# A graph-polynomial kernel on one core: x W^T behind the products of zeros, and four loads reordered

## The chip, the cores and the metric

The kernel runs on one core of a Trainium2 chip. The metric is the device time of one execution in microseconds; of several runs the median is given. The core's engines run side by side, each through its own list of instructions, and meet at semaphores: TensorE (products), VectorE, ScalarE, GpSimd (elementwise work, reductions, gathers) and SyncE (starts DMAs). ScalarE and GpSimd can start DMAs too.

## What is computed

A is a 1354 x 1354 adjacency matrix, x is 1354 x 64. Cut to what matters:

```python
S = laplacian(A)                       # A * d[:,None] * d[None,:], d = 1/sqrt(row sums)
P = I + S*t[0] + (S @ S)*t[1]          # t = sigmoid(theta)
P = laplacian(P)
P = P * (rank of each entry in its row < 4)
y = x + (P @ x) @ W.T + b
out = layernorm(y)                     # over the 64 columns
```

Keeping four entries in each row makes the last product a gather of four rows of x W^T, weighted and added up. So x W^T is needed in DRAM before the first gather, and the large product S @ S is what TensorE spends its time on.

## The kernel before

**Tiles.** The rows of A are cut into T = 11 tiles m (the last has 74 rows), and the sum over k into K = 12 blocks. Each operand is split into a high half and a low half of a 32-bit number, so that one product is three: high by high (`at_hi`, `b_hi`), low by high (`at_lo`, `b_hi`) and high by low (`at_hi`, `b_lo`). `at` is the transposed tile of A, scaled by its rows' sums and a gate; `b` is the block of A's rows. An output tile is 1354 columns wide and is computed in three chunks of at most 512 columns, one per PSUM bank.

**The first two tiles are computed while A arrives.** For k from 0 on, ScalarE makes `b_hi` and row sums (L297, and L312 with L316 for block 0, whose two column halves arrive as two loads), VectorE makes the reciprocal (L530), the scale (L534) and `b_lo` (`low`, L541). For block 0 VectorE makes the halves of `at` itself: `other_high` (L555), `diagonal_half` (L560 to L565) and `pair_low` (L550). L555 needs the row sums of block 0 (L568, L571, from both halves) and the gate (L315), which is a sigmoid of theta. Theta, an identity and the first pair of `at` tiles come in one load called `first`. L560 needs `t0_diag`, which GpSimd makes from the identity and the gate (L880). A ring of four slots holds the arriving rows; a load into a used slot waits for `low` of the block that was there.

**The other tiles** run in a loop over pairs (L466), each with its `at` tile loaded, scaled and split on the way by ScalarE and GpSimd. A tile's result is taken out of PSUM by ScalarE (L358, semaphore `evacuated`), which frees its PSUM half for the tile after next. VectorE meanwhile computes degrees in two rounds of dot products over all of A (L651), then ranks each tile (L705, L707, L698), GpSimd gathers (L875) and VectorE adds up (L765) and normalises. The last tile is computed in three chunks of columns, ranked one by one (L716); its last steps use TensorE again (L491, L511, L516) and end in L770 and the layernorm.

**The lists around the change.** SyncE's queue starts with the two halves of block 0 (L255, L256), then `xw` (x and W transposed, L257), then, for blocks 1 to 3, rows and pairs (L224, L227). ScalarE's own queue starts `first` (L309). TensorE starts with `WARM` = 12 products of zeros in bfloat16 (L409), which need nothing but a memset and write to a PSUM bank that nobody reads; then, as their operands come, the high products of block 0, the low-by-high products, the x W^T products (`y_products`, L402: 11 products, 22 records), and the high-by-low products, which wait for `low(0)`.

Of the kernel before, what the change touches and what calls it, by code (L numbers as in the profile page):

```python
# [5 lines left out]
def program(nc, x, adj, adj_tail, adj_t, pairs, first, xw_t, bias, tail_diags, out):  # L6
# [17 lines left out]
    N, C = x.shape  # L24
# [26 lines left out]
    XW = N - 128 * Y_SPLIT  # L51
    PICKED = 768
    FIRST = 256 + 128 + 4
    HEAD = 6
    WARM = 12

    def rows(t):
        return 128 if t < T - 1 else LAST

    with ExitStack() as ctx:  # L60
        def sb(name, shape, dt=f32):
            return ctx.enter_context(nc.sbuf_tensor(name, shape, dt))

        def sem(name):
            return ctx.enter_context(nc.semaphore(name))
# [7 lines left out]
        q = sb("q", [128, QS, N])  # L73
        row_vec = sb("row_vec", [128, N])
        h = sb("h", [128, T, C])
        keep = sb("keep", [128, PICKED + 132 + 2 * LAST])
# [71 lines left out]
        first_in, bias_in, x_in, xw_in, const_in = (  # L148
            sem("first_in"), sem("bias_in"), sem("x_in"), sem("xw_in"), sem("const_in"))
# [34 lines left out]
        def ring_slot(n):  # L184

            return n % RING if n < K + T else (K + T - 1 - (n - K - T)) % RING
# [15 lines left out]
        @block.sync  # L202
        def _(sp):
            def load_a(n):

                if n >= K + T:
                    sp.wait_ge(a_used, T + 1 + n - K - T)
                elif n >= K + RING:
                    sp.wait_ge(a_used, n - K - RING + 1)
                elif n >= RING:  # L210
                    sp.wait_ge(lo_full, n - RING + 1)
                if n >= K:
                    k = n - K if n < K + T else LOADS - 1 - n
                    src = adj[k * 128:k * 128 + rows(k), :]
                elif n >= KW:
                    src = adj_tail[(n - KW) * 128:(n - KW + 1) * 128, :]
                else:
                    src = adj[n * 128:(n + 1) * 128, :]
                s = ring_slot(n)
                if n == K + T - 1:  # L220
                    sp.dma_start(a_ring[0:EVEN, s, :], src[0:EVEN, :]).then_inc(a_in[s], 16)
                    sp.dma_start(a_ring[EVEN:LAST, s, :], src[EVEN:LAST, :]).then_inc(a_in[s], 16)
                else:
                    sp.dma_start(a_ring[0:src.shape[0], s, :], src).then_inc(a_in[s], 16)  # L224

            def load_pair(k):
                sp.dma_start(at_flat[:, 256 * k:256 * k + 256], pairs[k]).then_inc(pair_in[k], 16)  # L227

            def load_third(k):

                if k == Y:
                    sp.wait_ge(y_ready, 1)
                elif k:
                    if k > 1:
                        sp.wait_ge(pair_hi, k - 1)
                    if k < KW:
                        sp.wait_ge(pair_lo, k + 1)
                sp.dma_start(pair_raw[:, k, 0, :], adj_t[2, :, k, :]).then_inc(third_in[k], 16)

            def load_at(m):  # L240
                sp.wait_ge(lo_tail, max(m - 3, 1))
                sp.dma_start(at_raw[:, m % 2, :, :], adj_t[m]).then_inc(at_in[m % 2], 16)

            def spread(i):

                sp.wait_ge(turned, i + 1)
                for g in range(4):
                    sp.dma_start(vec_dram[i].rearrange("(t g c) -> g t c", g=4, c=32)[g],
                                 in_rows[32 * g:32 * g + T, :]).then_inc(vec_out, 16)
                sp.wait_ge(vec_out, 64 * (i + 1))  # L250
                if i:
                    sp.wait_ge(dots_done, i)
                sp.dma_start(row_vec[:, :], vec_dram[i][0:N].partition_broadcast(128)).then_inc(vec_in, 16)

            sp.dma_start(a_ring[:, 0, 0:HALF], adj[0:128, 0:HALF]).then_inc(half_in[0], 16)  # L255
            sp.dma_start(a_ring[:, 0, HALF:N], adj[0:128, HALF:N]).then_inc(half_in[1], 16)  # L256
            sp.dma_start(q[:, 0, 0:XW + C], xw_t).then_inc(xw_in, 16)  # L257
            for k in range(1, RING):
                load_a(k)
                load_pair(k)  # L260
            sp.dma_start(tail_diag, tail_diags).then_inc(const_in, 16)
            for k in range(RING, K + RING):
                load_a(k)
                if k < K:
                    load_pair(k)
                load_third(k - RING)
            spread(0)
            load_at(3)
            for n in range(K + RING, K + T):
                load_a(n)  # L270
            load_at(4)
            load_at(5)
            spread(1)
            for n in range(K + T, LOADS):
                load_a(n)
            spread(2)
            sp.wait_ge(y_out, 64)
            sp.wait_ge(dots_done, 2)
            sp.dma_start(y_keep.rearrange("p (t c) -> p t c", c=C),
                         y_dram[0:CUT, :].rearrange("(t p) c -> p t c", p=128)).then_inc(kept_in, 16)  # L280
            for m in range(6, T):
                load_at(m)
            sp.wait_ge(normed, T - 2)
            sp.dma_start(out[0:(T - 2) * 128, :].rearrange("(t p) c -> p t c", p=128),
                         h[:, 0:T - 2, :]).then_inc(stored, 16)
            sp.wait_ge(normed, T - 1)
            sp.dma_start(out[(T - 2) * 128:(T - 1) * 128, :], h[:, T - 2, :]).then_inc(stored, 16)
            sp.wait_ge(normed, T)
            sp.dma_start(out[(T - 1) * 128:(T - 1) * 128 + STORED, :], h[0:STORED, T - 1, :]).then_inc(stored, 16)
            sp.wait_ge(stored, 64)  # L290

        @block.scalar
        def _(act):
# [12 lines left out]

            act.wait_ge(cleared, 1)
            nc.scalar.activation(unread_gate[:, :], to_rows[:, 0:2], ACT.Sigmoid)  # L308
            act.dma_start(keep[:, PICKED - 256:PICKED - 256 + FIRST], first).then_inc(first_in, 16)  # L309
            for i, part in enumerate((slice(0, HALF), slice(HALF, EIGHTH))):  # L310
                act.wait_ge(half_in[i], 16)
                nc.scalar.activation(b_hi[:, 0, part], a_ring[:, 0, part], ACT.Copy,  # L312
# [73 lines left out]
        def _(pe):  # L386

            def product(m, k, left, right, chunks=CHUNKS, start=False, stop=False):

                for c, cw in chunks:  # L390
                    mm = nc.tensor.matmul(ps[:, m * SET + c:m * SET + c + cw], left[:, m, k, :],  # L391
                                          right[:, k, c:c + cw], start=start, stop=stop)
                return mm

            def y_products():
                pe.wait_ge(xw_in, 16)
                for i in range(T - Y_SPLIT):
                    for side in range(2):
                        m = side * Y_SPLIT + i
                        if side or m < Y_SPLIT:  # L400
                            p = slice(side * C, side * C + C)
                            mm = nc.tensor.matmul(y_ps[side][0:rows(m), i * C:i * C + C],  # L402
                                                  xt_sb[p, i * 128:i * 128 + rows(m)], wt_sb[p, :],
                                                  start=True, stop=True)
                mm.then_inc(y_mm, 1)

            pe.wait_ge(warm_ready, 1)
            for n in range(WARM):
                nc.tensor.matmul(ps[:, 2 * SET:2 * SET + BANK], warm[:, 0:128], warm[:, 128:128 + BANK],  # L409
                                 start=True, stop=True)  # L410
            pe.wait_ge(first_hi, 1)
            pe.wait_ge(part_ready, 1)
            product(1, 0, at_hi, b_hi, CHUNKS[0:1], start=True)
# [4 lines left out]
            pe.wait_ge(pair_lo, 1)  # L418
            for m in range(2):
                product(m, 0, at_lo, b_hi)  # L420
            y_products()
            pe.wait_ge(lo_full, 1)
            product(0, 0, at_hi, b_lo).then_inc(steps_done, 1)
            product(1, 0, at_hi, b_lo)
# [557 lines left out]
```

## Time and profile before

| | us |
|---|---|
| median of 3 runs | 235.07 |
| lowest, highest | 235.01, 238.15 |
| profiled execution | 235.93 |
| its span, first to last instruction | 234.1 |

In the profile a row of the timeline gives the start in us, the length, the engine, the line (L402 is line 402 of the code), the operation, output and inputs, and the number of instructions merged in the row; in brackets the idle time just before, and what ended it. PE is TensorE's products, PEld its weight loads, DVE VectorE, ACT ScalarE, POOL GpSimd, SPq SyncE's DMA queue. Ends of products are modelled; weight loads show the pace better. The chain of work is followed back from the last instruction, at each step to what released it.

| engine | busy us | share of the span |
|---|---|---|
| TensorE, products | 227.4 | 97% |
| VectorE | 163.8 | 70% |
| GpSimd | 147.1 | 63% |
| ScalarE | 79.2 | 34% |

### The profile page before, as it was taken

The numbers are of one execution on the slowest core, as the hardware profiler recorded it, in microseconds if no ns is written. First come the engines' busy times: TensorE is split into PE (matmuls) and PEld (weight loads), VectorE is DVE, ScalarE is ACT, GpSimd is POOL, SyncE is SP. The second block draws the span as 40 slices with busy tenths as digits, with TensorE's granted clock in tenths as the row PEclk, the third lists the DMA queues.
The fourth block names the chain that finished last, engine by engine and source line by source line (L and its number), as shares of the span: only waits on it lengthen the run. The fifth ranks groups of instructions, "written<-read, shape, count | busy, mean of one in ns | idle before, by whom it ended". The sixth has DMA issues, their size and how long they took to land.

```text
span 234.1 us, 3102 instructions
## 1 busy us (share of the span) xinstructions
PE 227.4 (97%) x1115; PEld 188.9 (81%) x1115; DVE 163.8 (70%) x291; ACT 79.2 (34%) x166; POOL 147.1 (63%) x152
## 2 busy tenths in 40 slices
PE   7899999999999999999999999999999999999993
PEld 2688888888888888888888888888888888876772
DVE  2899995447966097981691499599599637529784
ACT  4566765206401942011194054036018004020011
POOL 0139999954971498950148789779769788530550
PEclk9999999999999999999999999999999999999998
DMA  7999999558985348903803103102300110010300
GB/s 236 395 342 338 383 288 394 190 164 311 391 229 210 120 138 304 349 39 91 312 2 139 31 11 130 35 15 51 109 19 0 21 24 0 6 17 3 73 16 9
DMA packets 13631, 34.74 MB, mean 148 GB/s; under 512 B 3981, under 2 KB 7290, under 8 KB 13620
## 3 DMA queue, kind: packets, MB, share of 16 engines
q1 hardware_dynamic: 11620, 32.04, 39.0%
q0 software_dynamic: 1808, 2.37, 4.8%
q10 hardware_dynamic: 192, 0.21, 0.3%
q8 instruction: 4, 0.07, 0.1%
q14 instruction: 7, 0.06, 0.1%
HBM read 33.65 MB, written 0.96 MB: 148 GB/s over the span
## 4 chain that ended last, share of the span: by engine, by line
PE 95%; DMA 2%; DVE 1%; ACT 0%; issue 0%; DVEq 0%
PE ps L466 76%; PE ps L391 17%; DMA keep<-in_first 2%; PE ps L498 1%; PE ps L402 1%; PE ps L491 0%; ACT L308 0%; DVE at_hi L555 0%; PE ps L516 0%; PE ps L511 0%; DVE h L785 0%; ACT std L365 0%; DVE h L770 0%; DVE stats L775 0%; ACT t_gate L315 0%
## 5 line engine op out<-in xcount | busy, mean ns | idle before, releaser
L466 PE MATMUL ps<-b_hi,at_hi 128*128 128x512 f32 (+3 forms) x324 | 84.7, 368 | 0.0
L466 PE MATMUL ps<-b_lo,at_hi 128*128 128x512 f32 (+4 forms) x270 | 73.5, 368 | 0.0
L466 PE MATMUL ps<-b_hi,at_lo 128*128 128x512 f32 (+4 forms) x270 | 73.4, 368 | 0.0
L466 PEld LDWEIGHTS ps<-b_hi,at_hi 128*128 128x128 f32 (+1 forms) x324 | 56.1, 184 | 10.7
L875 POOL DMA_INDIRECT keep<-y_dram,top_at x40 | 43.1, 1079 | 22.1 <-issue 11.1
L466 PEld LDWEIGHTS ps<-b_lo,at_hi 128*128 128x128 f32 (+1 forms) x270 | 46.7, 184 | 8.9
L466 PEld LDWEIGHTS ps<-b_hi,at_lo 128*128 128x128 f32 (+1 forms) x270 | 46.8, 184 | 8.7
L651 DVE SCALAR_TENSOR_TENSOR keep<-a_ring,row_vec 128x1354 bf16<-128x1354 f32 (+1 forms) x22 | 39.9, 1814 | 18.9 <-DMA row_vec<-vec_dram 13.1
L337 ACT ACTIVATE at_raw<-at_raw,b_scale 128x128 f32<-128x128 f32 x87 | 26.3, 390 | 31.8 <-DMA at_raw<-in_adj_t 31.8
L765 DVE SCALAR_TENSOR_TENSOR h<-keep,coef,h 128x64 f32<-128x64 f32 (+1 forms) x42 | 15.6, 370 | 26.1 <-DMA keep<-y_dram,top_at 24.9
L346 ACT ACTIVATE at_hi<-at_raw 128x768 fp32r<-128x768 f32 x8 | 6.8, 848 | 56.6 <-POOL at_raw L851 43.4
L861 POOL TENSOR_TENSOR at_lo<-at_raw,at_hi 128x768 fp32r<-128x768 f32 x8 | 16.0, 1995 | 13.1 <-ACT at_hi L346 13.1
L705 DVE TENSOR_TENSOR q<-q,row_vec 128x1354 f32<-128x1354 f32 x10 | 17.0, 1702 | 8.2 <-DMA row_vec<-vec_dram 6.7
L847 POOL TENSOR_SCALAR at_raw<-at_raw,b_scale 128x128 f32<-128x128 f32 x9 | 7.2, 804 | 24.4 <-DMA at_raw<-in_adj_t 24.3
L358 ACT ACTIVATE q<-ps,d 128x1354 f32<-128x1354 f32 x10 | 13.8, 1378 | 14.7 <-PE ps L466 10.9
L391 PE MATMUL ps<-b_hi,at_hi 128*128 128x512 f32 (+1 forms) x72 | 17.2, 371 | 1.6 <-DVE at_hi L555 1.6
L826 POOL TENSOR_SCALAR at_raw<-at_raw,b_scale 128x128 f32<-128x128 f32 x12 | 12.1, 1011 | 8.1 <-DMA at_raw<-in_adj_t 8.0
L391 PEld LDWEIGHTS ps<-b_hi,at_hi 128*128 128x128 f32 x72 | 12.6, 189 | 4.5 <-DVE at_hi L555 2.1
L297 ACT ACTIVATE b_hi<-a_ring 128x1354 fp32r<-128x1354 f32 x11 | 14.6, 1330 | 4.8 <-DMA a_ring<-in_adj 2.5
L707 DVE MAX8 top<-q 128x8 f32<-128x1354 f32 x10 | 15.7, 1572 | 0.3
L541 DVE TENSOR_TENSOR b_lo<-a_ring,b_hi 128x1354 fp32r<-128x1354 f32 x10 | 15.7, 1575 | 0.0
L698 DVE FIND_INDEX8 top_at<-top,q 128x8 uint32<-128x1354 f32 x10 | 15.6, 1563 | 0.0
(125 smaller groups left out, 208.0 us busy)
## 6 DMA issues: line engine op xcount, KB each, us to landing
a_ring<-in_adj SPq DMA_DIRECT2D x26, 677.0 KB, 6.2
at_raw<-in_adj_t SPq DMA_DIRECT2D x8, 768.0 KB, 5.4
row_vec<-vec_dram SPq DMA_DIRECT2D x3, 677.0 KB, 3.8
at_raw<-in_pairs SPq DMA_DIRECT2D x11, 128.0 KB, 6.5
a_ring<-in_adj_tail SPq DMA_DIRECT2D x2, 677.0 KB, 8.6
a_ring<-in_adj SPq DMA_DIRECT2D x3, 338.5 KB, 3.2
at_raw<-in_adj_t SPq DMA_DIRECT2D x12, 64.0 KB, 6.1
keep<-y_dram,top_at POOLq DMA_INDIRECT x40, 2.5
```

What stands on the lines that cost most here:

```text
L297: nc.scalar.activation(b_hi[:, k, :], a_ring[:, k % RING, :], ACT.Copy, accum_out=rowsum[:, k:k + 1]).then_inc(hi_full, 1)
L337: nc.scalar.activation(at_raw[:, m % 2, k, :], at_raw[:, m % 2, k, :], ACT.Copy, scale=b_scale[:, k:k + 1]).then_inc(at_scaled, 1)
L391: mm = nc.tensor.matmul(ps[:, m * SET + c:m * SET + c + cw], left[:, m, k, :], right[:, k, c:c + cw], start=start, stop=stop)
L466: mm = nc.tensor.matmul(ps[0:w, base + c:base + c + cw], left[:, b, k, 0:w], right[:, k, c:c + cw], start=(k == 0 and n == 0), stop=(k == ...
L541: nc.vector.tensor_tensor(lo, a_ring[p, k % RING, :], b_hi[p, k, :].bitcast(f32), ALU.subtract).then_inc(lo_full, 1)
L651: nc.vector.scalar_tensor_tensor(unread[0:p, :], a_ring[0:p, s, :], 1.0, row_vec[0:p, :], ALU.mult, ALU.mult, accum_out=dot[0:p, t:t + 1]) ...
L698: nc.vector.max_index(top_at[0:p, m, :], top[0:p, m, :], q[0:p, m % QS, :]).then_inc(ranked, 1)
L705: nc.vector.tensor_tensor(s, s, row_vec[:, :], ALU.mult).then_inc(scaled, 1)
L707: nc.vector.max(top[:, m, :], s).then_inc(maxed, 1)
L765: nc.vector.scalar_tensor_tensor(h[0:p, m, :], picked[0:p, m % GS, j, :], coef[0:p, m, j:j + 1], h[0:p, m, :], ALU.mult, ALU.add).then_inc ...
L861: pool.tensor_tensor(at_lo[:, b, 0:HEAD, :], at_raw[:, b, 0:HEAD, :], at_hi[:, b, 0:HEAD, :].bitcast(f32), ALU.subtract).then_inc(lo_head, 1)
L875: pool.indirect_dma_start(picked[0:p, m % GS, j, :], None, y_dram if m < T - 1 else y_right_dram, bass.IndirectOffsetOnAxis(top_at[0:p, m, ...
```

## The change

Three edits. In SyncE's queue the load of `xw` goes between the two halves of block 0. The load of `first` leaves ScalarE's queue and goes into SyncE's, behind the second half and ahead of the ring. On TensorE there are nine products of zeros where there were twelve, and `y_products` follows them directly, ahead of the first product of the matrix. No computed value changes.

```diff
-    WARM = 12
+    WARM = 9
...
             sp.dma_start(a_ring[:, 0, 0:HALF], adj[0:128, 0:HALF]).then_inc(half_in[0], 16)
+            sp.dma_start(q[:, 0, 0:XW + C], xw_t).then_inc(xw_in, 16)
             sp.dma_start(a_ring[:, 0, HALF:N], adj[0:128, HALF:N]).then_inc(half_in[1], 16)
-            sp.dma_start(q[:, 0, 0:XW + C], xw_t).then_inc(xw_in, 16)
+            sp.dma_start(keep[:, PICKED - 256:PICKED - 256 + FIRST], first).then_inc(first_in, 16)
             for k in range(1, RING):
...
             nc.scalar.activation(unread_gate[:, :], to_rows[:, 0:2], ACT.Sigmoid)
-            act.dma_start(keep[:, PICKED - 256:PICKED - 256 + FIRST], first).then_inc(first_in, 16)
...
             for n in range(WARM):
                 nc.tensor.matmul(ps[:, 2 * SET:2 * SET + BANK], warm[:, 0:128], warm[:, 128:128 + BANK],
                                  start=True, stop=True)
+            y_products()
             pe.wait_ge(first_hi, 1)
...
             for m in range(2):
                 product(m, 0, at_lo, b_hi)
-            y_products()
             pe.wait_ge(lo_full, 1)
             product(0, 0, at_hi, b_lo).then_inc(steps_done, 1)
```

## Rows read from the trace of the kernel before

**Rows 1.** The page's chain that ended last, shares of the span by engine
```profile
PE 95%; DMA 2%; DVE 1%; ACT 0%; issue 0%; DVEq 0%
```

**Rows 2.** The chain in order of time: start, length, what
```profile
1.33 4.84 DMA keep<-in_first
...
6.99 2.99 PE ps L391 x12
9.99 1.40 PE ps L402 x22
...
48.67 177.93 PE ps L466 x864
```

**Rows 3.** Timeline of TensorE, its products of zeros and its weight loads to 12.5 us
```profile
1.25 4.11 PE L409 MATMUL ps<-q 128*128 128x512 bf16 x12 [1.25 <-DVE q L522]
...
3.35 0.15 PEld L409 LDWEIGHTS ps<-q 128*128 128x128 bf16 x1 [0.28 <-issue]
3.78 0.15 PEld L409 LDWEIGHTS ps<-q 128*128 128x128 bf16 x1 [0.28 <-issue]
4.12 0.75 PEld L409 LDWEIGHTS ps<-q 128*128 128x128 bf16 x4 [0.18 <-issue]
6.99 0.53 PEld L391 LDWEIGHTS ps<-b_hi,at_hi 128*128 128x128 f32 x3 [2.13 <-DVE at_hi L555]
...
8.46 1.18 PEld L391 LDWEIGHTS ps<-b_hi,at_lo 128*128 128x128 f32 x6
...
11.31 1.15 PEld L391 LDWEIGHTS ps<-b_lo,at_hi 128*128 128x128 f32 x6
```

**Rows 4.** Timeline of ScalarE and VectorE, first 10 us
```profile
3.72 0.77 ACT L312 ACTIVATE b_hi<-a_ring 128x677 fp32r<-128x677 f32 x1 [1.49 <-DMA a_ring<-in_adj]
...
4.72 0.63 DVE L568 TENSOR_REDUCE part_sum<-a_ring 128x1 f32<-128x458 f32 x1 [3.44 <-DMA a_ring<-in_adj]
...
6.50 0.44 DVE L555 TENSOR_SCALAR at_hi<-keep,rinv_k,t_gate 128x128 fp32r<-128x128 f32 x1 [0.76 <-ACT t_gate L315]
...
7.21 0.35 DVE L560 SCALAR_TENSOR_TENSOR keep<-keep,b_scale,t_diag 128x128 f32<-128x128 f32 x1 [0.20 <-POOL t_diag L880]
...
8.33 1.56 DVE L541 TENSOR_TENSOR b_lo<-a_ring,b_hi 128x1354 fp32r<-128x1354 f32 x1
```

**Rows 5.** Windows: length, busy by engine (PE, PEld, DVE, ACT, POOL), PEclk, DMA, GB/s
```profile
1.00:2.00 1.00, 0.75 (x2) 0.28 (x3) 0.29 (x6) 1.00 (x1) 0.00 (x0) 1.00 0.35 54
2.00:3.00 1.00, 1.00 (x4) 0.37 (x3) 0.00 (x0) 0.22 (x2) 0.00 (x0) 1.00 0.86 282
3.00:4.00 1.00, 1.00 (x4) 0.38 (x3) 0.00 (x0) 0.28 (x1) 0.00 (x0) 1.00 1.02 387
4.00:5.00 1.00, 1.00 (x6) 0.39 (x4) 0.28 (x1) 0.85 (x3) 0.00 (x0) 1.00 1.05 387
5.00:6.00 1.00, 0.36 (x2) 0.00 (x0) 0.67 (x3) 0.20 (x2) 0.00 (x0) 1.00 0.95 307
```

**Rows 6.** DMA: an issue, one queue's share from 4.0 to 4.5 us, and a landing
```profile
1.64 0.42 SPq L257 DMA_DIRECT2D q<-in_xw_t  x1
...
q10 hardware_dynamic: 102, 0.14, 80.2%
...
q<-in_xw_t SPq DMA_DIRECT2D x1, 389.0 KB, 4.9
```

**Rows 7.** Timeline at the start of tile m=5, ScalarE and TensorE
```profile
104.79 1.38 ACT L358 ACTIVATE q<-ps,d 128x1354 f32<-128x1354 f32 x1
...
106.62 2.02 PE L466 MATMUL ps<-b_hi,at_hi 128*128 128x512 f32 x9
```

**Rows 8.** Timeline of VectorE in the last 14 us
```profile
221.03 0.69 DVE L716 SCALAR_TENSOR_TENSOR q<-ps,d,row_vec 74x458 f32<-74x458 f32 x1 [1.15 <-PE ps L466]
...
226.64 0.61 DVE L716 SCALAR_TENSOR_TENSOR q<-ps,d,row_vec 74x384 f32<-74x384 f32 x1 [0.45 <-PE ps L466]
...
229.57 0.66 DVE L765 SCALAR_TENSOR_TENSOR h<-keep,coef,h 74x64 f32<-74x64 f32 x2
230.48 0.28 DVE L770 SCALAR_TENSOR_TENSOR h<-ps,e,h 74x64 f32<-74x64 f32 x1 [0.25 <-PE ps L516]
```

## The prediction

> **What bounds the kernel now.** I read the page's chain of work first: TensorE holds 95% of it [rows 1]. The chain in order of time says where TensorE takes over [rows 2]: until 6.17 us the path is the load of `first` (L309), then the gate (L315) and the first scaled tile (L555), and from 6.99 us it is TensorE alone: 12 products (L391), then 22 records of x W^T (L402, 1.40 us), then 180 more of L391, then L466. The list of waits shows no idle time for TensorE between 6.99 us and the last tile. So whatever TensorE does after 6.99 us costs its full time; whatever it does before is free, as long as it ends before L555 does. Third, the timeline of the first 12 us engine by engine [rows 3, 4], and fourth the bytes that the DMA engines moved in each microsecond [rows 5], because the change reorders the first four loads.
>
> **The products of zeros.** Twelve run from 1.25 us and are over at 5.36 us [rows 3]; the ninth, whose weights load at 4.12 us, is over before 4.8 us. Nothing waits for them, so removing three costs and gains nothing by itself; it clears TensorE for the x W^T products. Their weight loads are 0.43 us apart up to 3.78 us and about 0.2 us apart from 4.12 us on [rows 3]: 512 columns at 1.2 GHz, then at 2.4 GHz. The level was high again or still in the products that began at 6.99 us after a pause of 1.6 us (5.36 to 6.99; three loads in 0.53 us) [rows 3]. After the change there are two shorter pauses, so I charge nothing for the clock; it returns as a rival.
>
> **x W^T moved.** Its 1.40 us [rows 2] leaves the stretch between the low-half products (loads from 8.46 to 9.64 us) and the `b_lo` products (from 11.31 us) [rows 3], and goes behind the zeros, where TensorE now idles until 6.99 us. It stays free if xw lands by about 7.3 − 1.4 = 5.9 us. What waits behind it on TensorE is the first product alone.
>
> What replaces it as the thing waited for at the old place: the `b_lo` products need `low(0)` on VectorE, which ended at 8.33 + 1.56 = 9.89 us [rows 4], hidden under x W^T. That cover goes: they cannot begin at 9.64 us but at 9.89 + 0.05 = 9.94 us. The most that can be won is 11.31 − 9.94 = 1.37 us, less whatever makes `low(0)` later.
>
> **The loads in the new order.** From the code's shapes the halves of block 0 are 0.347 MB each, xw 0.398 MB, `first` 0.199 MB: 1.291 MB together, in both orders. The engines had moved 0.054 MB by 2.0 us, 0.336 by 3.0, 0.723 by 4.0, 1.110 by 5.0 and 1.417 by 6.0 [rows 5]. A load is seen some time after its last byte's place in that sum: half 0 (0.347 MB, 3.03 us) released ScalarE at 3.72 us, lag 0.7; with all four loads moved (1.291 MB, 5.59 us), `first` landed at 6.17 us [rows 2], lag 0.6, and xw at 1.64 + 4.9 = 6.5 us [rows 6], lag 0.95. With lags of 0.6 to 0.95 us:
> - xw, second: 0.745 MB, reached at 4.06 us, lands 4.7 to 5.0; I take 4.9. Then x W^T ends at 6.3 us, in the idle stretch.
> - half 1, third: 1.092 MB at 4.95 us, lands 5.55 to 5.9 (was 4.72 [rows 4]); I take 5.75.
> - `first`, fourth: 1.291 MB at 5.59 us, lands 6.2 to 6.54 (was 6.17); I take 6.35.
>
> The issue slots cost little: SyncE needs 0.42 us for one [rows 6], so the ring loads behind are issued one slot later, but they stand behind the same 1.291 MB as before and should land as before.
>
> Here a rule can be weighed against the rows. `first` had a queue of its own (q10), which from 4.0 to 4.5 us took 80.2% of the engines' time and moved 0.14 of its 0.199 MB [rows 6], ahead of much that SyncE had asked for earlier. The Trainium skill (DMA: Bandwidth & Descriptors, Queues, rings and completion order) says why: each DMA engine takes turns between the queues that have work for it. That rule speaks against this change, for in SyncE's queue `first` has no turn of its own. Taken alone it lets `first` be through soon after 4.5 us before and land near 5.2, so that the move to 6.35 would cost it 1.15 us, and the whole gain would shrink to about 0.2 us. The trace agrees with the turns but not with their worth: `first` landed at 6.17 us all the same [rows 2], so I count what it loses from there, 0.18 us.
>
> **What the later halves cost.** L555 was released by the gate 0.33 us after `first` landed (6.50 − 6.17) and had stood ready 0.76 us earlier [rows 4], so by half 1 it could have begun at 5.74, some 1.06 us with its dispatch after half 1 was seen (4.72). Now: max(5.75 + 1.06, 6.35 + 0.33) = 6.81 us, was 6.50. So the first product moves from 6.99 to 7.30 us. L560 waited 0.20 us for GpSimd's diagonal [rows 4]: it can begin 0.51 us after L555, or 1.04 us after `first` (7.21 − 6.17). Now max(6.81 + 0.51, 6.35 + 1.04) = 7.39 us, was 7.21. Everything VectorE does after it, `low(0)` included, is 0.18 us later; with the bounds of the landings 0.03 to 0.37 us. Because VectorE frees the ring's slots, I let this 0.18 us run through all loads and all VectorE and GpSimd work up to the end.
>
> So the `b_lo` products begin at 9.94 + 0.18 = 10.12 us, not 11.31: TensorE is 1.19 us earlier (bounds 1.00 and 1.34), the other engines 0.18 us later, 1.37 us apart.
>
> **Does the rest keep up?** Four places, from rows:
> - Tile m=5 needs tile 3 out of PSUM. That evacuation (L358) ended at 104.79 + 1.38 = 106.17 us; the tile's first product is the seventh of the nine at 106.62 us, 107.86 us [rows 7]. It hangs on VectorE's second row of dot products, not on TensorE. Margin 1.69 us, left 0.32.
> - At the end VectorE waited 1.15 us for chunk 1 of the last tile and 0.45 us for chunk 2 [rows 8]. Its work before came from rankings and gathers that do not follow TensorE. Together 1.60 us, left 0.23.
> - The last four gathers start when VectorE has ranked chunk 1; their sum (L765) was done 0.25 us before TensorE's (L770) [rows 8]. 1.15 + 0.25 = 1.40 us, left 0.03.
>
> All hold, narrowly. A tenth or two of lateness there comes off the gain, so I take 0.1 us off: 1.1 us. Against the profiled execution, 235.93 us (span 234.1 and 1.8 around it), that is 234.8 us; that execution lies 0.86 us above the median of the runs shown, 235.07, and off that median it is 234.0 us.
>
> **The rivals.**
> - The margins at the end or at tile 5 are used up, or the halves land at their late bounds: gain 0.1 to 0.8 us, 234.3 to 235.0 us. For it: margins of 0.03 to 0.3 us stand on one execution. Against: a chain late by 0.3 us still leaves 0.8.
> - The move doesn't do what it says, xw lands as late as now, at 6.5 us. Then x W^T ends at 7.9 us, twelve products at 0.2 us follow, and `b_lo` begins at 10.3 us: gain 1.0 less 0.1, 234.2 us. Only past 7.5 us would it take everything. Against: it stands 0.546 MB nearer the front.
> - Slower: the clock. With nine zeros and x W^T in small products, the level may fall, or not rise, until products after 7.3 us have run as long at 1.2 GHz as the zeros did, 1.25 to 4.1 us. 2.85 us at half pace is worth 1.43 us, against the gain of 1.1: 235.07 + 0.3 = 235.4 us. It decides once more than 2.2 us of real products run at the low level. For it: three of the four products of zeros that ran at the high pace go. Against: the 1.6 us pause in the kernel before did no harm [rows 3]. The Trainium skill (TensorE: Matmul & The Clock Gate, Part 1) has the low level as the default, to which an idle array returns; by that rule a gap ahead of xw is a risk, which the trace of before, with a longer gap, doesn't bear out.
> - `first`, without a turn of its own, comes late in SyncE's queue. Landing at 7.3 us instead of 6.35 it leaves 0.2 us of the 1.1, 234.9 us; past 7.5 us the kernel is slower. Against: that is a microsecond after all 1.291 MB had landed in the kernel before.
>
> **How the numbers follow.** Forecast (gain 0.8 to 1.4 us, 233.7 to 234.3): 0.60. Margins used up: 0.20. Late xw with part of the gain left: 0.06. Clock: 0.07. `first` late: 0.04. More than 1.4 us: 0.03. The range 233.4 to 235.4 us goes from the best bound with 0.3 us of spread between runs to the clock's case and leaves out about 0.12. None of the cases reaches 2% (4.7 us), about what a measurement of this kernel tells from no change, so nearly all the chance is there: faster 0.01, within 0.97, slower 0.02 (a chain of ranking and loads falling out of step for several microseconds, which no row here suggests).
>
> **What would show it.** x W^T between about 4.9 and 6.3 us; its records at 0.06 us each; the first L391 product near 7.3 us; L541 of block 0 ending near 10.1 us with the `b_lo` products right behind it; L466 beginning 1.2 us earlier; VectorE's waits of 1.15 and 0.45 us before L716 gone or nearly; no TensorE idle at tile 5. Wrong would be: records of L402 or L391 at twice their length (clock), a first product after 7.7 us (loads), or TensorE idle anywhere past 12 us (margins).

## The result and the profile after

The change makes the kernel slower by about 0.7%: the median went from 235.24 us (22 runs, 234.87 to 238.15) to 237.03 us (22 runs, 235.07 to 238.48), a ratio of 1.0066 with a 95% interval of 1.0049 to 1.0084. The ratio, here and below, is worked out from the fast runs alone and is not the quotient of the two medians (1.0076). Forecast were 234.0 us and a gain of 1.1 us.

| | before | after |
|---|---|---|
| profiled execution, us | 235.93 | 236.79 |
| its span, us | 234.1 | 235.0 |
| start of L466 (all other tiles), us | 48.67 | 49.55 |

The chain of work of the changed kernel in order of time (start, length, what), answering to [rows 2]:

```profile
2.11 5.03 DMA keep<-in_first
...
7.47 0.45 DVE at_hi L555
...
7.96 41.59 PE ps L391 x192
49.55 177.93 PE ps L466 x864
```

L466 takes 177.93 us in both kernels and starts 0.88 us later, which is the whole difference of the spans (235.0 − 234.1). So the loss is made ahead of 49.55 us. The timeline of TensorE's weight loads, answering to [rows 3], says where:

```profile
4.21 0.15 PEld L409 LDWEIGHTS ps<-q 128*128 128x128 bf16 x1 [0.28 <-issue]
5.20 1.38 PEld L402 LDWEIGHTS ps<-q 64*128 64x128 f32 x22 [0.84 <-DMA q<-in_xw_t]
7.96 0.53 PEld L391 LDWEIGHTS ps<-b_hi,at_hi 128*128 128x128 f32 x3 [1.38 <-DVE at_hi L555]
8.84 0.93 PEld L391 LDWEIGHTS ps<-b_hi,at_hi 128*128 128x128 f32 x3 [0.35 <-DVE at_hi L563]
9.86 2.16 PEld L391 LDWEIGHTS ps<-b_hi,at_lo 128*128 128x128 f32 x6
```

The x W^T products (L402) are where they were meant to be, from 5.20 to 6.6 us. But the first product of the matrix begins at 7.96 us, not at 6.99 as before. And from the second group on, products take about twice their time: six low-half loads last 2.16 us where they lasted 1.18 [rows 3]. The windows of the same execution (length, busy by engine PE, PEld, DVE, ACT, POOL, granted clock, DMA, GB/s) name the reason:

```profile
7.00:8.00 1.00, 0.04 (x1) 0.04 (x1) 0.53 (x3) 0.68 (x2) 0.54 (x1) 1.00 0.96 343
8.00:9.00 1.00, 1.00 (x4) 0.61 (x4) 0.76 (x3) 0.00 (x0) 0.07 (x1) 0.88 1.06 416
9.00:10.00 1.00, 1.00 (x3) 0.81 (x4) 1.00 (x3) 0.77 (x1) 0.00 (x0) 0.50 0.97 377
...
11.00:12.00 1.00, 1.00 (x4) 0.91 (x3) 0.93 (x4) 0.77 (x1) 0.00 (x0) 0.50 1.01 385
12.00:13.00 1.00, 1.00 (x6) 0.82 (x6) 0.97 (x4) 0.65 (x2) 0.00 (x0) 0.92 1.07 268
```

From 8.8 to 12.2 us the granted clock is 0.50, the level of 1.2 GHz. Before its first product of the matrix TensorE had stood idle for 1.38 us. The price can be summed from the windows: 0.12 + 3 × 0.50 + 0.08 = 1.70 us of full-speed time went missing, some of it while an operand was being waited for anyway.

Why the first product is late is on VectorE's timeline, answering to [rows 4]:

```profile
6.01 0.63 DVE L568 TENSOR_REDUCE part_sum<-a_ring 128x1 f32<-128x458 f32 x1 [4.72 <-DMA a_ring<-in_adj]
...
7.47 0.43 DVE L555 TENSOR_SCALAR at_hi<-keep,rinv_k,t_gate 128x128 fp32r<-128x128 f32 x1 [0.44 <-ACT t_gate L315]
...
9.29 1.56 DVE L541 TENSOR_TENSOR b_lo<-a_ring,b_hi 128x1354 fp32r<-128x1354 f32 x1
```

The second half of block 0 was seen at 6.01 us, not 4.72; `first` landed at 2.11 + 5.03 = 7.14 us, not 6.17.

So, against the profiled execution of before: the start is 0.97 us later (7.96 − 6.99), x W^T in the pause gives back 1.40 us [rows 2], and L466 is 0.88 us later. What is left, 0.88 − 0.97 + 1.40 = 1.31 us, is mostly TensorE at the lower level. That sum names a cost for each edit, but it rests on two executions, and the experiments show that the one of before was not a usual one.

### The profile page after: what moved, and what is told of

Its sections match the earlier page's. It is cut to its first block, busy times and chain, and to the rows that moved or that the text cites. A ratio compares the mean times of both kernels' runs of the same rounds, so it can differ in the third digit from the quotient of the medians.

```text
span 235.0 us, 3096 instructions
## 1 busy us (share of the span) xinstructions
PE 228.7 (97%) x1112; PEld 190.2 (81%) x1112; DVE 163.7 (70%) x291; ACT 78.9 (34%) x166; POOL 143.3 (61%) x152
## 3 DMA queue, kind: packets, MB, share of 16 engines
q0 software_dynamic: 1808, 2.37, 4.9%
## 4 chain that ended last, share of the span: by engine, by line
PE 95%; DMA 2%; DVE 1%; SPq 1%; issue 0%; ACT 0%; DVEq 0%
PE ps L466 76%; PE ps L391 18%; DMA keep<-in_first 2%; PE ps L498 1%; PE ps L491 0%; DVE at_hi L555 0%; SPq L257 0%; SPq L256 0%; PE ps L516 0%; SPq L255 0%; DVE h L785 0%; ACT std L365 0%; PE ps L511 0%; DVE h L770 0%; DVE stats L775 0%
## 5 line engine op out<-in xcount | busy, mean ns | idle before, releaser
L466 PE MATMUL ps<-b_hi,at_hi 128*128 128x512 f32 (+3 forms) x324 | 84.8, 368 | 0.0
L466 PE MATMUL ps<-b_lo,at_hi 128*128 128x512 f32 (+4 forms) x270 | 73.5, 369 | 0.0
L466 PE MATMUL ps<-b_hi,at_lo 128*128 128x512 f32 (+4 forms) x270 | 73.4, 368 | 0.0
L466 PEld LDWEIGHTS ps<-b_hi,at_hi 128*128 128x128 f32 (+1 forms) x324 | 56.1, 184 | 10.7
L466 PEld LDWEIGHTS ps<-b_lo,at_hi 128*128 128x128 f32 (+1 forms) x270 | 46.8, 184 | 8.8
L466 PEld LDWEIGHTS ps<-b_hi,at_lo 128*128 128x128 f32 (+1 forms) x270 | 46.8, 184 | 8.7
L861 POOL TENSOR_TENSOR at_lo<-at_raw,at_hi 128x768 fp32r<-128x768 f32 x8 | 14.9, 1866 | 13.5 <-ACT at_hi L346 13.5
L847 POOL TENSOR_SCALAR at_raw<-at_raw,b_scale 128x128 f32<-128x128 f32 x9 | 6.9, 772 | 24.5 <-DMA at_raw<-in_adj_t 24.3
L358 ACT ACTIVATE q<-ps,d 128x1354 f32<-128x1354 f32 x10 | 13.8, 1377 | 16.1 <-PE ps L466 12.6
L391 PE MATMUL ps<-b_hi,at_hi 128*128 128x512 f32 (+1 forms) x72 | 17.8, 381 | 1.2 <-DVE at_hi L555 1.2
L826 POOL TENSOR_SCALAR at_raw<-at_raw,b_scale 128x128 f32<-128x128 f32 x12 | 10.0, 836 | 9.6 <-DMA at_raw<-in_adj_t 9.6
L541 DVE TENSOR_TENSOR b_lo<-a_ring,b_hi 128x1354 fp32r<-128x1354 f32 x10 | 15.6, 1561 | 0.0
```

What stands on the lines that cost most here:

```text
L466: mm = nc.tensor.matmul(ps[0:w, base + c:base + c + cw], left[:, b, k, 0:w], right[:, k, c:c + cw], start=(k == 0 and n == 0), stop=(k == ...
L541: nc.vector.tensor_tensor(lo, a_ring[p, k % RING, :], b_hi[p, k, :].bitcast(f32), ALU.subtract).then_inc(lo_full, 1)
L861: pool.tensor_tensor(at_lo[:, b, 0:HEAD, :], at_raw[:, b, 0:HEAD, :], at_hi[:, b, 0:HEAD, :].bitcast(f32), ALU.subtract).then_inc(lo_head, 1)
```

## The experiments

Four explanations stood against each other. **The clock**: three zeros fewer leave TensorE at, or let it fall to, the lower level when the real products come. **The loads**: the new order makes half 1 and `first` too late. **The margins**: an earlier TensorE gains nothing, because tile 5 or the end binds. **The base**: the profiled execution of before was itself unusual, so that the gain read from it was never there. Each kernel ran 12 times beside runs of the kernel before on the same chip (two of them 11 times, one once); a ratio is to those.

### The loads alone

```diff
             sp.dma_start(a_ring[:, 0, 0:HALF], adj[0:128, 0:HALF]).then_inc(half_in[0], 16)
-            sp.dma_start(a_ring[:, 0, HALF:N], adj[0:128, HALF:N]).then_inc(half_in[1], 16)
             sp.dma_start(q[:, 0, 0:XW + C], xw_t).then_inc(xw_in, 16)
+            sp.dma_start(a_ring[:, 0, HALF:N], adj[0:128, HALF:N]).then_inc(half_in[1], 16)
+            sp.dma_start(keep[:, PICKED - 256:PICKED - 256 + FIRST], first).then_inc(first_in, 16)
...
-            act.dma_start(keep[:, PICKED - 256:PICKED - 256 + FIRST], first).then_inc(first_in, 16)
```

> Only the loads are reordered; twelve zeros and x W^T stay where they were before. Theory A (two losses add up: first comes about 1.0 us late in SyncE's queue, and TensorE's clock falls ahead of the first products): first lands near 7.1 us, the first product and low(0) come 1.0 us late, 236.2 us; TensorE pauses some 2.6 us before the first product, so a fallen clock may add up to 1.4 us. Theory B (the loads alone explain the loss): 236.2 us, products at 0.2 us each throughout. Theory C (the clock alone explains it, the loads cost nothing): 235.3 us.

Measured: 238.37 us (236.18 to 240.37), ratio 1.0090 (1.0046 to 1.0134). TensorE's weight loads, timeline:

```profile
5.43 0.10 PEld L409 LDWEIGHTS ps<-q 128*128 128x128 bf16 x1 [0.22 <-issue]
8.83 2.06 PEld L391 LDWEIGHTS ps<-b_hi,at_hi 128*128 128x128 f32 x6 [3.30 <-DVE at_hi L555]
10.98 1.74 PEld L391 LDWEIGHTS ps<-b_hi,at_lo 128*128 128x128 f32 x6
```

The loads by themselves are a loss: the second half landed 5.6 us after its issue and `first` 5.7, so that the first product came at 8.83 us. And with twelve zeros, but a pause of 3.30 us where the kernel before has 2.13 [rows 3], the clock was at 0.50 from 9 to 12 us here too. So in this execution the late loads are paid for twice: by the wait, and by the low clock behind it. How late they land is itself no fixed number: the same order of loads gave 4.4 and 5.0 us from issue to landing in the changed kernel. The median lies above the 237.6 us that theory A allowed with a fallen clock; by the ratio (237.3 us) it is just under them, and well above the 236.2 of theory B.

### `first` back in its own queue

Against the changed kernel:

```diff
-            sp.dma_start(keep[:, PICKED - 256:PICKED - 256 + FIRST], first).then_inc(first_in, 16)
...
+            act.dma_start(keep[:, PICKED - 256:PICKED - 256 + FIRST], first).then_inc(first_in, 16)
```

> The changed kernel with the load of first back on ScalarE's queue; xw stays between the halves. Theory A: first lands near 6.2 to 6.5 us, half 1 near 6.0, first product near 7.6; without a fallen clock 0.9 us faster than before, 234.3 us, and up to 1.3 us more in executions where the clock falls. Theory B: 234.3 us in all executions. Theory C: about 236.5 us, no better than the changed kernel.

Measured: 236.18 us (234.91 to 238.18), ratio 1.0005 (0.9956 to 1.0054). `first` landed 3.8 us after its issue, but the second half, now behind xw, was seen at 6.16 us and the first product came at 7.61; the clock was 0.50 from 8 to 11 us. Inconclusive on time (the interval reaches from a gain of 0.4% to a loss nearly as large as that of the change), but its profile is clear in one thing: with `first` early, the second half alone held the first product back, and the clock fell all the same.

### Five products of zeros behind x W^T

Against the changed kernel, at the end of `y_products`:

```diff
+                for n in range(5):
+                    mm = nc.tensor.matmul(ps[:, 0:BANK], warm[:, 0:128], warm[:, 128:128 + BANK],
+                                          start=True, stop=True)
```

> The changed kernel with five more products of zeros behind x W^T, which fill TensorE's pause before the first product. They write to the bank of tile 0, which the first product of that tile overwrites. Theory A: the clock stays up, the loads stay late: 235.24 + 1.0 - 1.37 = 234.9 us, at most 235.3, about 2 us below the changed kernel. Theory B: no change, 237.0 us. Theory C: 233.9 us.

Measured: 235.97 us (235.06 to 237.85), ratio 1.0016 (0.9976 to 1.0056). TensorE's weight loads:

```profile
6.44 0.76 PEld L406 LDWEIGHTS ps<-q 128*128 128x128 bf16 x5
8.13 0.53 PEld L391 LDWEIGHTS ps<-b_hi,at_hi 128*128 128x128 f32 x3 [0.93 <-DVE at_hi L558]
9.01 0.53 PEld L391 LDWEIGHTS ps<-b_hi,at_hi 128*128 128x128 f32 x3 [0.35 <-DVE at_hi L566]
9.60 1.17 PEld L391 LDWEIGHTS ps<-b_hi,at_lo 128*128 128x128 f32 x6
11.08 1.14 PEld L391 LDWEIGHTS ps<-b_lo,at_hi 128*128 128x128 f32 x6 [0.31 <-DVE b_lo L544]
```

The first product is even later than in the changed kernel (8.13 us; `first` landed at 7.31), yet L466 begins 1.12 us earlier, at 48.43: the low-half loads take 1.17 us, not 2.16, and the granted clock stays at 1.00. That speaks for the clock. The median lies above the 235.3 us that theory A allowed, though. Five of the twelve executions are above 236.9 us, with a mean granted clock of 0.998 to 1.000; whether the clock or late loads made them is not shown.

### TensorE's part alone

```diff
-    WARM = 12
+    WARM = 9
...
+            y_products()
             pe.wait_ge(first_hi, 1)
...
-            y_products()
             pe.wait_ge(lo_full, 1)
```

> TensorE's part of the change alone (nine zeros, x W^T behind them), the loads in the order of before. xw lands near 6.5 us, x W^T runs from 6.5 to 7.9 and twelve products follow: b_lo products from 10.35 us instead of 11.31. Theory A: 234.3 us with the clock up; TensorE pauses some 1.7 us ahead of x W^T, and where the clock falls up to 1.4 us more. Theory B: 234.3 us. Theory C: 236 us or more, as in the changed kernel.

Measured: 236.52 us (234.59 to 238.08), ratio 1.0022 (0.9980 to 1.0065). The profiled execution took 234.59 us. Its chain:

```profile
1.64 4.44 DMA q<-in_xw_t
...
6.12 1.47 PE ps L402 x22
7.58 39.74 PE ps L391 x192
47.33 177.93 PE ps L466 x864
```

Here L466 begins 1.34 us earlier than in the profiled execution of before (48.67), and the span is 232.8 us, 1.3 shorter than 234.1. All that TensorE gains at the start arrives at the end: the margins don't bind. In that execution the granted clock is 1.00 in every window from 7 to 13 us; nine of the other eleven took over 236.0 us, five of them with a mean granted clock of 0.990 or 0.991. The median is where theory C had it, while the ratio (235.7 us) is at the upper end of theory A, so the time doesn't choose between them.

### Nine zeros alone

```diff
-    WARM = 12
+    WARM = 9
```

> The kernel before with nine products of zeros instead of twelve, nothing else. Theory A (the clock falls when TensorE's work ahead of the first products is short or thin): TensorE's pause grows from 1.6 us to 2 us or more, the clock falls in more of the executions; those cost 1.5 to 3 us, the median lies between 235.2 and 237. Theory B (the loads alone explain the loss): 235.2 us and as few slow executions as before.

Measured: 236.79 us (234.94 to 237.97), ratio 1.0050 (1.0022 to 1.0078); eight of twelve executions above 236.5 us. TensorE's weight loads in the profiled execution:

```profile
4.21 0.15 PEld L409 LDWEIGHTS ps<-q 128*128 128x128 bf16 x1 [0.28 <-issue]
7.50 0.53 PEld L391 LDWEIGHTS ps<-b_hi,at_hi 128*128 128x128 f32 x3 [3.13 <-DVE at_hi L555]
8.38 0.78 PEld L391 LDWEIGHTS ps<-b_hi,at_hi 128*128 128x128 f32 x3 [0.35 <-DVE at_hi L563]
9.25 2.16 PEld L391 LDWEIGHTS ps<-b_hi,at_lo 128*128 128x128 f32 x6
```

The windows of the same execution:

```profile
8.00:9.00 1.00, 1.00 (x4) 0.55 (x4) 0.93 (x5) 0.65 (x1) 0.00 (x0) 0.79 1.04 426
9.00:10.00 1.00, 1.00 (x5) 0.81 (x4) 1.00 (x1) 0.77 (x2) 0.00 (x0) 0.50 0.98 380
...
11.00:12.00 1.00, 1.00 (x5) 0.42 (x3) 0.93 (x4) 0.77 (x2) 0.00 (x0) 0.50 0.92 335
```

Nothing is moved here and no load touched; three products of zeros are gone, on which nothing waits, and the kernel is slower by 0.5% (1.64 us between the medians). The same 2.16 us for the low-half loads, the same 0.50 as in the changed kernel.

### `first` back, and the zeros behind

Against the changed kernel, `first` goes back to ScalarE's queue as in the experiment on it alone, and five products of zeros stand at the end of `y_products`:

```diff
+                for n in range(5):
+                    mm = nc.tensor.matmul(ps[:, 0:BANK], warm[:, 0:128], warm[:, 128:128 + BANK],
+                                          start=True, stop=True)
```

> The changed kernel with first back on ScalarE's queue and five more products of zeros behind x W^T (to the bank of tile 0, overwritten by its first product). Theory A: half 1 still lands near 6.1 us, first product near 7.6, b_lo products near 10.4, clock up in nearly all executions: 234.3 us, and the executions above 237 us that the same kernel without these zeros has are gone. Theory B: 234.3 us too, but no narrower than without the zeros.

Measured: 235.58 us (234.98 to 236.95), ratio 1.0012 (0.9992 to 1.0033), clock 1.00. In the profiled execution half 1 landed 5.2 us after its issue and `first`, in its own queue, 5.3: both late, and no better than the kernel before. Without the zeros (`first` back alone) five of twelve executions took 237.3 us and more, with them none of eleven. The two ran on different chips, where six and one of 35 executions of the kernel before took that long, so part of this may be the chips' doing. The 234.3 us that both theories gave was not reached.

### Loads as before, x W^T behind fourteen zeros

```diff
-    WARM = 12
+    WARM = 14
...
+            y_products()
             pe.wait_ge(first_hi, 1)
...
-            y_products()
             pe.wait_ge(lo_full, 1)
```

> Loads as before, x W^T behind fourteen products of zeros, which last until about 5.6 to 6.0 us, close to where xw lands (6.1 to 6.5). Theory A: x W^T ends at 7.5 to 7.9 us, b_lo products begin at 9.9 to 10.3 us, the clock stays up: 233.9 to 234.3 us, with few executions above 236. Theory B: the same median, no narrower than with nine zeros (236.5 median, 234.6 to 238.1).

Measured: 235.47 us (235.11 to 235.76), ratio 1.0002 (0.9981 to 1.0022). The narrowest spread of all, and no gain. Neither theory's time (233.9 to 234.3 us) came. In the profiled execution the zeros ran at their slow pace to 5.9 us, xw landed at 1.64 + 4.9 = 6.5 us, x W^T followed at 6.64, and the first product came at 8.04, although its operand (L555) was ready at 6.15: what was saved behind is spent in front, since x W^T cannot begin before xw is there.

### `first` third in SyncE's queue, ahead of xw

```diff
             sp.dma_start(a_ring[:, 0, HALF:N], adj[0:128, HALF:N]).then_inc(half_in[1], 16)
+            sp.dma_start(keep[:, PICKED - 256:PICKED - 256 + FIRST], first).then_inc(first_in, 16)
             sp.dma_start(q[:, 0, 0:XW + C], xw_t).then_inc(xw_in, 16)
...
-            act.dma_start(keep[:, PICKED - 256:PICKED - 256 + FIRST], first).then_inc(first_in, 16)
```

> The kernel before with first in SyncE's queue, but third, ahead of xw: half 0, half 1, first, xw. TensorE as before. If first was late in the changed kernel for the bytes ahead of it (theory A): 0.893 MB are moved at about 4.45 us and it lands at 5.1 to 5.9, half 1 near 4.7; L555 0.2 to 0.5 us earlier, 234.7 to 235.0 us with the clock up. If it is late because SyncE's queue is slow for it as such (rival): it lands at 6.2 us or later, 235.2 us or more.

Measured: 235.44 us (234.95 to 236.72), ratio 1.0014 (0.9994 to 1.0033). In the profiled execution half 1 was seen at 4.64 us, `first` landed 3.7 us after its issue, the first product came at 6.17 and the `b_lo` products at 10.48. So in this execution SyncE's queue was no bad place for `first`; in the profiles above, fourth, behind xw, was. But the 234.7 to 235.0 us expected of it were missed. It is no faster than the kernel before, which raised the question what the kernel before usually does.

### The kernel before, profiled again

No edit.

> The kernel before, profiled once more. Theory D (the profile that the prediction went by is not the usual execution: in it first landed late, at 6.2 us, and that is the 0.86 us by which it lies above the median): first lands near 5.1 to 5.3 us, 3.8 to 4.0 us after its issue; half 1 at 4.6 to 4.8 sets L555 near 5.8, the first product near 6.2, the b_lo products near 10.5, L466 near 47.9, 235.0 to 235.3 us. Rival: first lands near 6.2 again, the first product comes near 7.0 us, and the 0.86 us lie elsewhere.

Measured: 235.26 us. The row of the gate on ScalarE's timeline:

```profile
5.08 0.20 ACT L315 ACTIVATE t_gate<-keep 128x2 f32<-128x2 f32 x1
```

TensorE's weight loads in the same execution:

```profile
5.49 0.15 PEld L409 LDWEIGHTS ps<-q 128*128 128x128 bf16 x1 [0.28 <-issue]
6.13 1.64 PEld L391 LDWEIGHTS ps<-b_hi,at_hi 128*128 128x128 f32 x6 [0.49 <-DVE at_hi L555]
...
10.66 1.14 PEld L391 LDWEIGHTS ps<-b_lo,at_hi 128*128 128x128 f32 x6
```

And its chain in order of time:

```profile
1.25 5.30 PE ps L409 x12
6.55 2.79 PE ps L391 x12
9.34 1.40 PE ps L402 x22
10.74 37.28 PE ps L391 x180
48.02 177.93 PE ps L466 x864
```

This bears out theory D, in one execution. `first` landed 3.7 us after its issue and the gate started at 5.08 us, 1.1 us earlier than in the execution that the forecast was read from (`first` at 6.17 [rows 2]). All twelve zeros ran at the slow pace, 0.43 us apart, and ended at 6.55 us, later than L555 had its tile ready (6.08): by the chain not a load but the zeros release the first product here. L466 begins at 48.02 us, 0.65 earlier than 48.67, and the time is 0.67 us shorter (235.26 for 235.93).

### The change with twelve zeros

Against the changed kernel:

```diff
-    WARM = 9
+    WARM = 12
```

> The changed kernel with twelve products of zeros instead of nine. Theory A with D (late loads cost about 2 us against a usual execution, moved x W^T gives 1.4 back, the rest is the clock): the clock is up by the time x W^T runs, but TensorE still pauses more than a microsecond before the first product; between 235.8 (clock up) and 237.0 us. Rival (nine zeros are the whole loss): 235.2 us.

Measured: 235.65 us (235.07 to 236.27), ratio 1.0004 (0.9980 to 1.0028). TensorE's weight loads:

```profile
5.74 1.33 PEld L402 LDWEIGHTS ps<-q 64*128 64x128 f32 x22 [0.42 <-issue]
7.82 0.53 PEld L391 LDWEIGHTS ps<-b_hi,at_hi 128*128 128x128 f32 x3 [0.75 <-DVE at_hi L555]
8.71 0.53 PEld L391 LDWEIGHTS ps<-b_hi,at_hi 128*128 128x128 f32 x3 [0.35 <-DVE at_hi L563]
9.29 1.17 PEld L391 LDWEIGHTS ps<-b_hi,at_lo 128*128 128x128 f32 x6
10.78 1.15 PEld L391 LDWEIGHTS ps<-b_lo,at_hi 128*128 128x128 f32 x6 [0.31 <-DVE b_lo L541]
```

Two windows of the same execution:

```profile
9.00:10.00 1.00, 1.00 (x6) 0.81 (x6) 1.00 (x2) 1.00 (x2) 0.00 (x0) 1.00 0.93 371
10.00:11.00 1.00, 1.00 (x6) 0.65 (x5) 0.96 (x3) 0.48 (x3) 0.00 (x0) 1.00 1.13 453
```

With the three zeros put back, the same moves cost nothing and gain nothing; the interval lies wholly below that of the change (1.0049 to 1.0084), and it leaves out the forecast's gain of 1.1 us (0.47%). Against the 235.48 us of the kernel before beside it this is the rival's case, in which the nine zeros are the whole loss; theory A's 235.8 to 237.0 us were missed. Nine zeros alone, 0.50%, and these moves, 0.04%, come to 0.54%; the whole change measured 0.66%, within the noise of the two. The `b_lo` products begin at 10.78 us; in the kernel before profiled again, at 10.66. That is the change without its loss: x W^T takes 1.33 us less behind the low products, and later loads plus the uncovered `low(0)` (L541, for which the `b_lo` products now wait) take it back.

### Holding the clock up to the first product

Against the changed kernel, with twelve zeros in front and eight more at the end of `y_products`:

```diff
-    WARM = 9
+    WARM = 12
...
+                for n in range(8):
+                    mm = nc.tensor.matmul(ps[:, 0:BANK], warm[:, 0:128], warm[:, 128:128 + BANK],
+                                          start=True, stop=True)
```

> The changed kernel with twelve products of zeros ahead of x W^T and eight more behind it, so that TensorE is busy until close to the first product and the clock has no occasion to fall. What is left is the cost of the loads less the moved x W^T. Theory A with D: 235.8 us, 0.6 us above the kernel before, and no execution above 237. Rival (nine zeros are the whole loss): 235.2 us or less.

Measured: 236.42 us (235.59 to 237.95), ratio 1.0026 (0.9994 to 1.0059); a miss. The zeros in front ran at 0.43 us to 6.5 us, x W^T to 8.0, and the eight behind to 9.5:

```profile
6.48 1.49 PEld L402 LDWEIGHTS ps<-q 64*128 64x128 f32 x22 [0.83 <-issue]
8.04 1.41 PEld L406 LDWEIGHTS ps<-q 128*128 128x128 bf16 x8
9.57 1.26 PEld L391 LDWEIGHTS ps<-b_hi,at_hi 128*128 128x128 f32 x6
```

The operands had been ready since about 8 us: the filling itself became the path. The recorded clock was 1.00, and it bought nothing.

### Fourteen zeros in the kernel before

```diff
-    WARM = 12
+    WARM = 14
```

> The kernel before with fourteen products of zeros instead of twelve. If the executions of the kernel before above 236 us are those whose clock was not up for the first products: the median stays at 235.1 to 235.3 us and the executions above 236 us (5 to 13 in 35) are gone. Rival (they come from the loads): as many of them as before.

Measured: 235.65 us (235.33 to 236.65), ratio 0.9988 (0.9953 to 1.0024). The profiled execution, 236.49 us, happened to have `first` late. Its chain:

```profile
1.33 5.42 DMA keep<-in_first
...
7.57 0.87 PE ps L391 x3
...
49.24 177.93 PE ps L466 x864
```

It can be laid beside the one of nine zeros: `first` landed at 6.75 and 6.68 us, the first product came at 7.57 and 7.50, and L466 at 49.24 and 50.69. From nearly the same start the execution with nine zeros loses 1.45 + 0.07 = 1.52 us; the clock was 1.00 in the one and 0.50 from 9 to 12 us in the other. None of these twelve executions took over 237 us, where four of 29 of the kernel before beside them took over 238; those four have a mean granted clock of 0.988 to 0.993, and no other of the 29 is under 0.995. As it was put, the expectation missed: four of the twelve are still above 236 us, and eight of the 29 are. What is missing is the group with the low clock, and twelve executions are too few to show by themselves that the two zeros removed it. So two things vary from execution to execution: `first` about a microsecond late, and the clock; the first can come without the second, as here.

## Why the prediction was wrong, point by point

**"Removing three costs and gains nothing by itself."** This step failed, and the sign with it. Nothing waits for the zeros, and the sum priced them by that. By themselves they are worth 0.5% (nine alone), and putting them back takes the loss away (the change with twelve). The rival on the clock had the mechanism and nearly the size (1.43 us for 2.85 us at half pace; the pair above gives 1.52), with a chance of 0.07; its time, 235.4 us, missed because it set this price against a gain of 1.1 us that the change with twelve zeros does not show. The argument against it was that a pause of 1.6 us "did no harm" in the kernel before [rows 3]. That took one execution for a rule. There the level had risen during the zeros, with four of them at the fast pace, and the forecast itself named the loss of three of these four as speaking for the rival; with the kernel before profiled again it had not risen by the twelfth.

The Trainium skill (TensorE: Matmul & The Clock Gate, Part 1) has the low level as the default, to which an idle array returns, and says that how long the start stays at it varies between runs. The traces agree with both: the granted clock was back at 0.50 after pauses between weight loads of 1.25 to 3.3 us (`first` back, the change, nine zeros, the loads alone), though it held through 2.25 us with fourteen zeros ahead (the kernel before with fourteen), and the fast pace set in at the ninth product of zeros in one execution and at none of the twelve in another of the same kernel.

**xw second, x W^T in the pause.** Right. xw landed 3.5 us after an issue at 1.17 us (forecast 4.9 us; TensorE started on it at 5.20), the 22 records took 1.38 us, 0.06 each, and the rival that it would come as late as before is out.

**Half 1 at 5.75 us, `first` at 6.35.** The order was right, the terms were mis-sized, past their bounds of 5.9 and 6.54. Half 1 was seen at 6.01 us in the change, 6.23 with twelve zeros and 6.37 with zeros behind; `first` at 7.14, 7.0 and 7.31. The sum of bytes was nearly right: the windows of the changed kernel give 0.041, 0.306, 0.720, 1.068 and 1.385 MB at 2, 3, 4, 5 and 6 us, close to [rows 5], so, if the queue is served in the order of issue, half 1's last byte has its place at 5.1 us and that of `first` at 5.7, each 0.1 us later than forecast. The lags were longer than taken: 0.9 us and 1.4 us in the change, 1.1 and 1.1 with twelve zeros, where 0.6 to 0.95 were read from half 0, xw and `first` in a queue of its own. The first product was due at 7.30 and came at 7.96, past the 7.7 that the forecast had named as the sign of late loads.

**The rule of turns "taken alone" gives 0.2 us.** The forecast noted that by this rule `first` would have landed near 5.2 us in the kernel before, and set the rule aside because the trace had 6.17. In the second profile of that kernel it landed 3.7 us after an issue at 1.33, near 5.1. The Trainium skill (DMA: Bandwidth & Descriptors, Queues, rings and completion order) was the better guide there: by it the gain came to 0.2 us, and the change with its twelve zeros shows none. A load in its own queue landed 3.7 to 3.9 us after its issue in four profiles and 4.8 to 5.4 in four others; the forecast rested on one of the later kind.

**The base.** This is the second step that failed: the gain of 1.19 us. The profiled execution lay 0.86 us above the median, and the forecast took that off as a constant while reading its gain from the same execution. Both can't be had. The lateness of `first` is what sets that execution, 0.67 us longer, apart from the second one, and it was also part of what the gain was read from: the `b_lo` products at 11.31 us [rows 3] are at 10.66 in the second profile. From there the forecast's own 10.12 us would have left 0.54 us of its 1.19, and with the loads as they landed nothing.

**`low(0)`'s cover.** Right: with the clock held, the `b_lo` products wait 0.31 us for it (zeros behind, twelve zeros).

**"All hold, narrowly."** They hold, and not narrowly. In TensorE's part alone 1.34 us won at the start came out at the end, and VectorE still waited 2.37 us for chunk 1 of the last tile (its row in that execution, answering to [rows 8]):

```profile
219.69 0.69 DVE L716 SCALAR_TENSOR_TENSOR q<-ps,d,row_vec 74x458 f32<-74x458 f32 x1 [2.37 <-PE ps L466]
```

Nor are these waits a fixed reserve. The kernel before waited 1.15 us there in the first profile and 2.62 in the second, and took tile 3 out of PSUM (L358) from 104.79 us on in the first [rows 7] and from 102.61 in the second. So margins of 0.03 to 0.3 us read from one execution said nothing.

**What stays open.** Only profiled executions show where the clock stood. For the others there is the mean granted clock of the whole span. In the kernel before it sorts them: 11 of the 99 executions beside the experiments have 0.993 or less, and they took 237.55 to 238.38 us, the other 88 at most 237.11. The change has 0.993 or less in 16 of 22 executions, nine zeros alone in 4 of 12, TensorE's part alone in 5, `first` back in 2, the loads alone in 10, and the seven other versions, the change with twelve zeros among them, in none of 82. This bears out the clock beyond the profiles. But a high mean does not prove a high level: in the changed kernel 237.74 us stands beside 1.000 and 235.07 beside 0.997. Since slow zeros at the start are recorded as 1.00, a level that rose only behind the first real products would be too; that this is what those executions did is not shown. So how much of the spread of one kernel is the clock and how much a late `first` was not measured; that the medians differ by the three zeros was. None of the versions was faster than the kernel before.

## What to carry to other kernels

Work on which nothing waits can still be what keeps an engine at its speed: before filler is cut, the question is what the pause behind it does to the work that follows, and an experiment with that one edit alone answers it. A gain of half a per cent can't be read from one execution: where the profiled time lies off the median, first find what was unusual in it, since the gain may be that very thing. And a load that is moved back in a queue is priced by the lags of loads that stood as far back, not of those in front.

## What was not expected of the hardware

Three products of zeros of 0.43 us each, with nothing waiting for them, moved a kernel of 235 us by 1.64 us in the median. The same load from the same queue landed 3.7 us after its issue in one execution of a kernel and 4.8 in another. And the granted clock is recorded as 1.00 from the start of a span until its first change, although the zeros run 0.43 us apart there (512 columns at 1.2 GHz); how far apart the weight loads are tells the level at the start, the windows don't.
